# Router statistics of x1: squares added over the tiles on GpSimd, and one statistics pass for two tiles

**Trace summary.** How to read it: one execution, slowest core, us unless ns; L and a number is a source line. 1 busy time by engine, 2 the same in 40 slices (tenths; PEclk the granted TensorE clock), 3 DMA queues, 4 the chain that set the end, 5 groups by cost and what they waited for, 6 DMA issues and landing times.

```text
span 1023.1 us, 15368 instructions; the slowest of 8 cores (1020.1 to 1023.1 us)
## 1 busy us (share of the span) xinstructions
PE 970.1 (95%) x6684; PEld 628.2 (61%) x6684; DVE 430.7 (42%) x488; ACT 74.7 (7%) x79; POOL 84.6 (8%) x124
## 2 busy tenths in 40 slices
PE   0658999999999999999999999999999999999998
PEld 0225666666666666666666666666666666666665
DVE  3014766667556765576524322222122212221223
ACT  0642100000000000000002000000000000000000
POOL 7000111100110011010000000000000000000000
PEclk9979999999999999999999999999999999999999
DMA  9999999999999999999548366655665566556611
GB/s 139 168 163 171 168 170 169 171 168 152 145 147 146 149 142 148 145 145 147 85 70 125 54 133 124 104 103 105 123 113 98 103 120 115 98 105 117 123 43 42
DMA packets 36723, 129.22 MB, mean 126 GB/s; under 512 B 2480, under 2 KB 2864, under 8 KB 36656
## 3 DMA queue, kind: packets, MB, share of 16 engines
q0 software_dynamic: 31616, 111.16, 71.8%
q1 hardware_dynamic: 5040, 17.08, 4.3%
HBM read 222.60 MB, written 16.78 MB: 234 GB/s over the span
## 4 chain that ended last, share of the span: by engine, by line
PE 90%; DMA 5%; DVE 1%; another core or an unknown queue 1%; POOL 1%; issue 1%; ACT 1%; DVEq 0%; ACTq 0%; POOLq 0%
PE pslot L454 86%; DMA X<-xt_in 5%; PE pslot L582 1%; PE pslot L607 1%; PE pstat L472 1%; POOL X L175 1%; ACT sq L216 1%; DVE uu__52 L331 0%; DVE W L279 0%; PE pmisc L466 0%; PE pmisc L480 0%; PE pstat L498 0%; DVE tt__51 L326 0%; DVE X L332 0%
## 5 line engine op out<-in xcount | busy, mean ns | idle before, releaser
L454 PE MATMUL pslot<-X,W 128*128 128x342 bf16 x6144 | 921.7, 309 | 21.6 <-DMA X<-xt_in 21.0
L454 PEld LDWEIGHTS pslot<-X,W 128*128 128x128 bf16 x6144 | 596.2, 98 | 334.9 <-issue 34.2
L425 DVE SCALAR_TENSOR_TENSOR tt__51<-nbc,pslot 128x1026 f32<-128x1026 f32 x31 | 39.9, 1288 | 312.8 <-PE pslot L582 312.8
L326 DVE SCALAR_TENSOR_TENSOR tt__51<-nbc,pslot 128x1026 f32<-128x1026 f32 x32 | 41.2, 1288 | 117.4 <-PE pslot L454 117.3
L291 DVE TENSOR_TENSOR W<-W,mb 128x4096 bf16<-128x4096 bf16 x30 | 68.8, 2292 | 7.4 <-DVE mb L288 5.0
L240 ACT ACTIVATE sq<-X 128x1024 bf16<-128x1024 bf16 x32 | 33.8, 1057 | 410.6 <-DVE X L332 410.6
L260 DVE TENSOR_TENSOR MK<-MK 128x2048 bf16<-128x2048 bf16 x32 | 39.0, 1218 | 51.9 <-DMA MK<-mk_in 51.9
L206 POOL DMA_DIRECT2D W<-w_in x32 | 22.8, 714 | 444.2 <-PE pslot L582 389.2
L167 POOL DMA_DIRECT2D MK<-mk_in x32 | 23.0, 720 | 346.1 <-DVE ms L266 345.2
L431 DVE SCALAR_TENSOR_TENSOR X<-uu__52,cst,X 128x1024 f32<-128x1024 f32 x31 | 39.8, 1284 | 5.1 <-DVE uu__52 L428 4.7
L332 DVE TENSOR_TENSOR X<-uu__52,X 128x1024 bf16<-128x1024 f32 x32 | 39.2, 1225 | 3.7 <-DVE uu__52 L331 0.5
(11 more groups left out here) (94 smaller groups left out, 150.1 us busy)
## 6 DMA issues: line engine op xcount, KB each, us to landing
W<-w_in POOLq DMA_DIRECT2D x62, 1024.0 KB, 12.8
MK<-mk_in POOLq DMA_DIRECT2D x32, 1024.0 KB, 12.0
yt_out<-X SPq DMA_DIRECT2D x31, 512.0 KB, 8.3
X<-xt_in POOLq DMA_DIRECT2D x16, 512.0 KB, 39.6
W<-w_in POOLq DMA_DIRECT2D x8, 256.0 KB, 71.3
W<-a_in POOLq DMA_DIRECT2D x1, 1024.0 KB, 10.4
X<-b_in POOLq DMA_DIRECT2D x1, 1024.0 KB, 16.7
yt_out<-X SPq DMA_DIRECT2D x2, 171.0 KB, 2.7
```

What stands on the lines that cost most here:

```text
L326: v.scalar_tensor_tensor(as3(tt_[:]), as3(nbc[:]), colsum(slot), pieces3(slot), op0=ALU.mult, op1=ALU.add).then_inc(sEv, 1)
L425: v.scalar_tensor_tensor(as3(tt_[:]), as3(nbc[:]), colsum(slot), pieces3(slot), op0=ALU.mult, op1=ALU.add).then_inc(sFe, 1)
L454: ins = t.matmul(piece(slot, c), lhs(i, kt), src[:, kt, PC * c:PC * (c + 1)], start=start, stop=stop, skip_group_check=True)
```

**Timings so far.**

- time, median of 3 runs: 1024.52 us (1024.4 to 1049.0)
- profiled execution, its own time: 1024.61 us
- its span (slowest core; all 8 cores 1020.1 to 1023.1): 1023.1 us
- PE busy: 970.1 us (95%)
- DVE busy: 430.7 us (42%)
- ACT busy: 74.7 us (7%)
- POOL busy: 84.6 us (8%)
- L454, the large matmuls: 921.7 us, 309 ns each
- L472, all statistics matmuls (of x and of x1): 23.4 + 13.6 + 9.8 us
- granted TensorE clock, mean of each core: 0.989 to 0.995 of full speed

**Task.**

```python
x = x + attn(layernorm(x))     # attn: x @ (W1 * block_mask).T, blocks of 32 x 32, 4096 x 4096
x = x + ffn(layernorm(x))
# ffn(x): base = x @ W_base.T + b_base
#         probs = softmax(x @ W_router.T)            (8 experts), top 2, renormalised
#         h = x @ A.T (8 experts x rank 16); h *= combine; lora = h @ B.T * 2
#         base + lora
# layernorm: (x - mean) / sqrt(var + 1e-5) over the 4096 features, no gain or bias
```

**Modification.** The sum of the squares of x1 is no longer made by matmuls per tile. GpSimd adds the bf16 squares of every tile into `acc`, 128x1024 in fp32 (`add_squares`), in its program behind the weight loads. At the end two fp32 matmuls with ones sum `acc` over the partitions into the free PSUM slot (`square_sums`), and ScalarE copies the sums to `ssq`. The statistics matmuls take the router part of two output tiles in one group of four (`stat_pair`): the even tile in column groups 0 and 1, the odd one in 2 and 3. `turn_stats` adds them by a new selection pattern `selp` and takes the squares with `selq`. The turn, the flip and the broadcasts of the second round stand later in TensorE's program. The space for `acc` is made by putting `ltok`, `tok` and `rt` into parts of `cst` and X that are no longer used, and by a smaller `onesb`. The diff, cut:

```diff
@@ -48,9 +48,10 @@
         tt_ = e(nc.sbuf_tensor([128, TC], F32))
         uu_ = e(nc.sbuf_tensor([128, TC], F32))
         sq = e(nc.sbuf_tensor([128, 2, T], BF16))
-        cst = e(nc.sbuf_tensor([128, 580], F32))
+        cst = e(nc.sbuf_tensor([128, 620], F32))
+        acc = e(nc.sbuf_tensor([128, T], F32))
         wrs = e(nc.sbuf_tensor([128, NT, 32], BF16))
-        onesb = e(nc.sbuf_tensor([128, 128], BF16))
+        onesb = e(nc.sbuf_tensor([128, 32], BF16))
         onesf = e(nc.sbuf_tensor([128, 128], F32))
         idb = e(nc.sbuf_tensor([128, 128], BF16))
         bdb = e(nc.sbuf_tensor([128, 128], BF16))
@@ -62,9 +63,6 @@
         eps = e(nc.sbuf_tensor([128, 1], F32))
         wsum = e(nc.sbuf_tensor([128, 8], F32))
         crb = e(nc.sbuf_tensor([128, 8], F32))
-        ltok = e(nc.sbuf_tensor([128, 80], F32))
-        tok = e(nc.sbuf_tensor([128, 64], F32))
-        rt = e(nc.sbuf_tensor([128, 10, 64], F32))
         psl = [e(nc.psum_tensor(f"pslot{i}", [128, 1536], F32)) for i in range(2)]
         pS = e(nc.psum_tensor("pstat", [128, 512], F32))
         pM = e(nc.psum_tensor("pmisc", [128, 512], F32))
@@ -75,8 +73,13 @@
         ln2f = xflat[:, 0:8192].bitcast(F32)
         ln1f = x1flat[:, 16 * TC:16 * TC + 1024].bitcast(F32)
         ssb = [ln1f[:, 0:512], ln2f[:, 0:512]]
+        rt = ln2f[:, 1024:1664].rearrange("p (i c) -> p i c", c=64)
+        ssq = ln2f[:, 512:1024]
+
+        ltok, tok = cst[:, 0:80], cst[:, 128:192]
         bdf, idf = cst[:, 0:128], cst[:, 128:256]
         sel, pick = cst[:, 256:276], cst[:, 276:292]
+        selp, selq = cst[:, 580:600], cst[:, 600:620]
         bias, wr32 = cst[:, 292:324], cst[:, 324:580]
         bp = xflat[:, 8192:8192 + D]
         hw = xflat[:, 12288:12288 + TC]
@@ -119,6 +122,8 @@
         sEv = e(nc.semaphore("first_product_psum_free"))
         sX1 = e(nc.semaphore("x1_tile_ready"))
         sQ1 = e(nc.semaphore("x1_squares_ready"))
+        sAc = e(nc.semaphore("x1_squares_added"))
+        sSq2 = e(nc.semaphore("x1_square_sums_done"))
         sS2 = e(nc.semaphore("x1_stats_matmuls_done"))
         sA = e(nc.semaphore("lora_a_done"))
         sAe = e(nc.semaphore("lora_a_psum_free"))
@@ -179,6 +184,14 @@
                 for q in range(4):
                     g.dma_start(W[:, n, 1024 * q:1024 * (q + 1)], w1_in[n, :, 1024 * q:1024 * (q + 1)],
                                 max_dma_last_dim=8192).then_inc(sWq[n - 1][q], 16)
+
+            def add_squares(m):
+                g.wait_ge(sQ1, m + 1)
+                if m == 0:
+                    g.tensor_copy(acc[:], sq[:, 0, :]).then_inc(sAc, 1)
+                else:
+                    g.wait_ge(sAc, m)
+                    g.tensor_tensor(acc[:], acc[:], sq[:, m % 2, :], op=ALU.add).then_inc(sAc, 1)
 
             load_mask(0)
             load_w1(0)
@@ -193,8 +206,11 @@
             for n in range(3, NT):
                 load_mask(n)
                 load_w1(n)
+                if n >= 5:
+                    add_squares(n - 5)
             g.wait_ge(sP, NT - NWB + 1)
             g.dma_start(W[:, NT % NWB, :], a_in, max_dma_last_dim=8192).then_inc(sW[NT % NWB], 16)
+            add_squares(NT - 5)
             for n in range(NT):
                 i = NT + 1 + n
                 if i - NWB < NT:
@@ -204,7 +220,10 @@
                 else:
                     g.wait_ge(sF, i - NWB - NT)
                 g.dma_start(W[:, i % NWB, :], w2_in[n], max_dma_last_dim=8192).then_inc(sW[i % NWB], 16)
+                if n < 3:
+                    add_squares(NT - 4 + n)
                 if n == 2:
+                    add_squares(NT - 1)
                     g.wait_ge(sP, NT)
                     g.dma_start(bp, b_in, max_dma_last_dim=8192).then_inc(sBp, 16)
 
@@ -236,10 +255,12 @@
                 if n < 2:
                     a.wait_ge(sS1, NT)
                 else:
-                    a.wait_ge(sS2, 2 * (n // 2))
+                    a.wait_ge(sAc, n - 1)
                 a.activation(sq[:, n % 2, :], X1[:, n, 0:T], AF.Square).then_inc(sQ1, 1)
-            a.wait_ge(sS2, NT)
+            a.wait_ge(sS2, 1)
             sums_out(1)
+            a.wait_ge(sSq2, 1)
+            a.activation(ssq[0:64, :], psl[1][0:64, 0:512], AF.Copy).then_inc(sSc, 1)
             deviation(1)
             a.wait_ge(sDf, 1)
             a.activation(rt[:, 5, :], rt[:, 4, :], AF.Exp).then_inc(sEx, 1)
@@ -297,8 +318,8 @@
                 v.wait_ge(sLt, r + 1)
                 if r == 1:
                     own(v.tensor_copy(crb[:], pM[:, 128:136]))
-                own(v.tensor_copy(ltok[:], pM[:, 0:80]))
-                lt3 = ltok[:].rearrange("p (t c) -> p t c", c=10)
+                own(v.tensor_copy(ltok, pM[:, 0:80]))
+                lt3 = ltok.rearrange("p (t c) -> p t c", c=10)
                 own(v.tensor_copy(mean_t, lt3[:, :, 8]))
                 own(v.tensor_tensor(m2_t, mean_t, mean_t, op=ALU.mult))
                 v.tensor_tensor(var_t, lt3[:, :, 9], m2_t, op=ALU.subtract).then_inc(sVr, 1)
@@ -473,13 +494,32 @@
                                    start=first, stop=last, skip_group_check=True)
                 return ins
 
+            def stat_pair(m0, first, last):
+
+                for q in range(4):
+                    m, h = m0 + q // 2, q % 2
+                    ins = t.matmul(pS[32 * q:32 * (q + 1), :], wrs[:, m, :], X1[:, m, 512 * h:512 * (h + 1)],
+                                   start=first, stop=last, skip_group_check=True)
+                return ins
+
+            def square_sums():
+                t.wait_ge(sAc, NT)
+                for h in range(2):
+                    ins = t.matmul(psl[1][32 * h:32 * (h + 1), 0:512], onesf[:, 0:32], acc[:, 512 * h:512 * (h + 1)],
+                                   start=True, stop=True, skip_group_check=True)
+                ins.then_inc(sSq2, 1)
+
             def turn_stats(r):
-                t.wait_ge(sSc, r + 1)
                 lt = pM[:, 0:80].rearrange("p (h b c) -> p h b c", h=2, c=10)
+                t.wait_ge(sSc, 3 if r == 1 else 1)
                 for b in range(4):
                     ins = t.matmul(lt[:, :, b, :], ssb[r][:, 128 * b:128 * (b + 1)],
-                                   sel.rearrange("p (h c) -> p h c", c=10),
-                                   start=(b == 0), stop=(b == 3), skip_group_check=True)
+                                   (selp if r == 1 else sel).rearrange("p (h c) -> p h c", c=10),
+                                   start=(b == 0), stop=(r == 0 and b == 3), skip_group_check=True)
+                    if r == 1:
+                        ins = t.matmul(lt[:, :, b, :], ssq[0:64, 128 * b:128 * (b + 1)],
+                                       selq[0:64, :].rearrange("p (h c) -> p h c", c=10),
+                                       start=False, stop=(b == 3), skip_group_check=True)
                 ins.then_inc(sLt, 1)
 
             def flip(r):
@@ -538,9 +578,8 @@
                     if n >= 2 and n + 1 < NT and kt == (22 if n < 7 else 8):
                         block_sums(n + 1)
                     if n >= 2 and n % 2 == 0 and kt == 20:
-                        for m in (n - 2, n - 1):
-                            t.wait_ge(sQ1, m + 1)
-                            stat4(wrs[:, m, :], X1, m % 2, m, m == 0, False).then_inc(sS2, 1)
+                        t.wait_ge(sX1, n)
+                        stat_pair(n - 2, n == 2, False)
                 ins.then_inc(sP, 1)
 
             t.wait_ge(sW[NT % NWB], w_landed(NT))
@@ -553,10 +592,11 @@
                     t.wait_ge(sIni, 2)
                     t.matmul(pM[:, 128:136], onesf[:], wsum[:], start=True, stop=True, skip_group_check=True)
                 if kt == 14:
-                    for m in (NT - 2, NT - 1):
-                        t.wait_ge(sQ1, m + 1)
-                        stat4(wrs[:, m, :], X1, m % 2, m, False, m == NT - 1).then_inc(sS2, 1)
-                if kt == 19:
+                    t.wait_ge(sX1, NT)
+                    stat_pair(NT - 2, False, True).then_inc(sS2, 1)
+                if kt == 18:
+                    square_sums()
+                if kt == 23:
                     turn_stats(1)
             ins.then_inc(sA, 1)
 
@@ -585,11 +625,11 @@
                 if n < NT - 1:
                     for kt in range(NT):
                         mm3(slot, i, kt, X1, kt == 0, False)
-                        if n == 0 and kt == 3:
+                        if n == 0 and kt == 7:
                             flip(1)
-                        if n == 0 and kt == 8:
+                        if n == 0 and kt == 11:
                             broadcast(1, 0)
-                        if n == 0 and kt == 13:
+                        if n == 0 and kt == 15:
                             broadcast(1, 1)
                         if n == 1 and kt == 20:
                             t.wait_ge(sBp, 16)
```

(16 more changed lines are left out.)

**Effect.** The edit hardly moved the run time (+0.24%).

| | before | after |
|---|---|---|
| time, median of 12 runs each | 1024.62 us | 1027.0 us |
| ratio after to before, 95% interval | | 1.0024 (1.0013 to 1.0035) |
| span of the profiled execution, slowest core | 1023.1 us | 1027.6 us |
| spans of the eight cores in it | 1020.1 to 1023.1 us | 1021.6 to 1027.6 us |

The kernel became slower by 0.24%, about 2.4 us. The runs with one die disturbed (up to 1155.65 us, on either side) are left out of the ratio, not of the medians.

The account below looks back on a forecast made before the run. The prediction took TensorE to bound the kernel from the first product tile to the end. Its terms, 4.4 - 1.6 - 0.7 = 2.1 us less, gave 1022.4 us, with a range of 1019.8 to 1025.6 us.

Parts of the forecast that it names:

- square sums: LoRA pass on TensorE: two fp32 sums over the accumulated squares add 0.3 to 2.2 us, taken as 1.6 us.
- square steps in the turn: Turn on TensorE: eight more small fp32 matmuls add 0.4 to 0.8 us, since the existing eight took 0.80 us.
- the sum on TensorE: TensorE's whole program: 4.4 us removed, less 1.6 and 0.7 us added, leaves 2.1 us less.
- square matmuls gone: x1 statistics insertions: one group of four matmuls, 0.275 us, goes from each of 16, saving 4.4 us.
- wait for the last addition: Before the square sums: GpSimd's last add has 3.7 us, twice VectorE's 1.23 us would fit, so no wait.
- only TensorE's own work counts: First product tile to the end: TensorE is always busy, so VectorE and ScalarE savings give nothing unless a new wait arises.
- a way to the other side: Square sums and turn: a GpSimd add of 6 us or more stalls TensorE some 4 us, giving 1026.5 us.

**Why the prediction was wrong.**

The forecast was 1022.4 us, 2.1 us faster, with 1019.8 to 1025.6 us as the range. Measured were 1027.0 us, 2.4 us slower. The main cause is the fp32 work on TensorE in the LoRA pass that replaces the square matmuls, with the wait and the fall of the clock that hang on it: with it left out (no square sums, no square steps in the turn) and GpSimd adding as before, the kernel took 1021.66 us, 0.9972 of before.

The step that failed is the sum on TensorE, 4.4 us of matmuls gone, less 1.6 us for the square sums, less 0.7 us for eight more matmuls in the turn. Below, "last stretch" is from the eviction of tile 31 of the first product to the first eviction of the second, and the numbers are of a core whose clock stays up:

| term | forecast, us | measured, us |
|---|---|---|
| square matmuls gone | -4.4 | -1.9 (3.5 taken from TensorE) |
| square sums | +1.6 | +1.1 |
| square steps in the turn | +0.7 | +1.7 |
| wait for the last addition | 0 | +0.7 |
| together | -2.1 | +1.6 |
| fall of the clock behind the turn, on the cores that have it | 0 | +1.7 |

The measured 2.4 us lie between 1.6 us and 3.3 us, the sums for a core without and with the fall of the clock.

1. The forecast held that only TensorE's own work counts, unless a new wait reaches it. As a rule that was right: VectorE worked 57 us more, and in the first product the additions cost TensorE only 0.6 to 1.1 us (from the first eviction of tile 2 to that of tile 31 it took 411.61 us with GpSimd's additions cut to one column, 412.2 to 412.7 us with whole ones). A new wait did reach it, in point 4.

2. The gain was put at 0.275 us for each of 16 insertions, half of the 0.55 us that two groups of four matmuls took. The group that is left takes 0.33 us, so 0.22 us are saved each time, 3.5 us in all. Halving the time of two groups that ran one behind the other was the wrong price for one group alone. The even tile, which took 14.80 us from eviction to eviction, takes 14.59 us. Of the 3.1 us that the 14 insertions between tile 2 and tile 31 save, 1.6 us came out (414.3 to 412.7 us, mean of the cores); with 0.2 us of the last stretch that makes the 1.9 us. The additions took 1.1 us in this profile. The other 0.4 us were not taken apart; between tiles 2 and 4 alone the cores of the kernel before differ by 2.2 us.

3. The square sums were forecast at 1.6 us and cost 1.1 us (the last stretch took 43.01 us without and 44.10 us with them). The 0.7 us for eight more matmuls in the turn were too small: the turn went from 0.80 to 2.42 us and the matmuls behind it from 7.05 to 7.15 us, 1.7 us in all. It was priced as more of the same steps, but the new steps have 64 rows and stand between steps of 128, and each then costs 0.33 us. With the steps of one row count grouped, the same work took 1.79 us.

4. The forecast gave the last addition 3.7 us, from the last square to the square sums, and held that twice VectorE's 1.23 us would still fit. That was right of the addition itself (2.13 us) and wrong of the chain ahead of it. The addition of tile 30 meets VectorE's multiply of tile 31, which took 2.98 instead of 1.23 us. The last square was therefore ready 1.7 us later, and TensorE waited: the last stretch took 44.79 us, and 44.10 us with the additions cut to one column, 0.69 us less.

5. A fall of TensorE's granted clock to 0.50 (1.2 GHz) right behind the turn was not in the forecast. It costs 1.66 us (8.81 instead of 7.15 us for the 48 matmuls there) on every core that falls to it. Four cores of the profiled execution had it. With the turn's steps grouped none had it, and the time was 1024.42 us, 1.0001 of before.

The forecast named a way to the other side, a stall before the square sums, but for an addition of 6 us or more; the addition took 2.15 us, and the stall was 0.7 us. Its 1026.5 us lie close to the measured time by chance: that path is not the one that was taken.

**What to carry to other kernels.**

Work moved out of a dense stream is paid for where its remainder is put back in: price the remainder by the form of its instructions (rows, type, neighbours), not by their number, and keep matmuls of one row count together. On a metric that takes the slowest of eight cores, an event that hits some of the cores can count nearly in full: with the fall of the clock on four of eight cores the kernel was at 1.0024 of before, with the turn grouped and no fall at 1.0001, a difference of 2.4 us where the profile has 2.3 us on the cores that were hit. An addition given to GpSimd also lengthened the VectorE operation with two SBUF inputs that it met (1.23 us became 2.95 us or more), so the chain up to the last addition was longer than the addition alone.

**What was not expected of the hardware.**

- Eight small fp32 matmul steps with 128 and 64 rows in alternation, 2.4 us, are followed by a fall of the granted clock to 0.50 (1.2 GHz), gone within 5 us, on some of the cores, though PE is busy in the records throughout: 4, 3, 7 and 2 of 8 cores in the four profiled kernels that had the alternation, none of 8 in each of the four that had not, the kernel before among them. In two groups, 1.8 us, the same steps had no such effect; whether the alternation or the length decides was not tested. The Trainium skill, "TensorE: Matmul & The Clock Gate", section "A second HAM failure mode: psum-queue depth-cycling", tells of a clock that goes to and fro where TensorE idles very briefly between groups of matmuls. Here the clock falls once behind the turn and comes back; the records show no such small gaps, so that they are the cause is argued and not shown.
- A GpSimd addition of 128x1024 (fp32 and bf16 in, fp32 out) takes 2.15 us, 1.75 times VectorE's 1.23 us for a multiply of that size. The Trainium skill, "GPSIMD Engine Reference", section "Elementwise — side-by-side cycle accounting", has 1.96 for an fp32 addition of 2048 elements. Where the two met, VectorE's fp32 multiply grew from 1.23 us to 2.95 to 3.13 us, and to 3.9 us in five early tiles; it ended 1.09 us after the addition each time.
- Four bf16 matmuls of 512 columns in the four column groups take 0.33 us alone; two such groups one behind the other take 0.55 us.
